# Normalising gathered token rows on GpSimd instead of ScalarE in a two-pass expert layer

## The diff under test

From the third tile of each pass on, GpSimd makes xn by `tensor_scalar` (times the scale, plus the shift), the first half of a tile behind the two gathers of a loop turn and the second half behind its two scatters. The first two tiles of a pass stay on ScalarE. There are two xn buffers instead of one, used in turn.

```diff
-        xn = sb("xn", [P, SUB, D])
+        xn = [sb(f"xn{k}", [P, SUB, D]) for k in range(2)]
...
+                def normalise(tile, s):
+
+                    a = G[tile.slot][:, s, :]
+                    if s == 0:
+                        pool.wait_ge(gath[tile.slot], tile.moved())
+                        pool.wait_ge(xt_ready, (tile + -2).done())
+                        if tile.j == 2:
+                            pool.wait_ge(xn_ready, (tile + -1).done())
+                    ins = g.tensor_scalar(xn[tile.k][:, s, 0:D - 1], a[:, 0:D - 1], a[:, D + 1:D + 2], a[:, D:D + 1], ALU.mult,
+                                          ALU.add)
+                    if s == SUB - 1:
+                        ins.then_inc(xn_ready, 1)
...
                         gather(tile + AHEAD, idx)
+                    if j + 2 < NJ:
+                        normalise(tile + 2, 0)
                     if j >= BEHIND:
                         pool.wait_ge(o_ready, (tile + -BEHIND).done())
                         scatter(tile + -BEHIND, idx)
+                    if j + 2 < NJ:
+                        normalise(tile + 2, 1)
...
                 def normalise(tile):
                     act.wait_ge(gath[tile.slot], tile.moved())
-                    if tile.j >= 1:
-                        act.wait_ge(xt_ready, (tile + -1).done())
                     for s in range(SUB):
                         g = G[tile.slot]
-                        ins = nc.scalar.activation(xn[:, s, 0:D - 1], g[:, s, 0:D - 1], ACT.Identity,
+                        ins = nc.scalar.activation(xn[tile.k][:, s, 0:D - 1], g[:, s, 0:D - 1], ACT.Identity,
                                                    bias=g[:, s, D:D + 1], scale=g[:, s, D + 1:D + 2])
                     ins.then_inc(xn_ready, 1)
...
                         x_high(tile + 1)
-                    if j + 2 < NJ:
-                        normalise(tile + 2)
                     high(tile, 1)
...
-                            ins = nc.tensor.transpose(XTP[:, s * P:(s + 1) * P], xn[:, s, :], ident[:])
+                            ins = nc.tensor.transpose(XTP[:, s * P:(s + 1) * P], xn[(tile + 1).k][:, s, :], ident[:])
...
-            v.memset(xn[:, :, D - 1:D], 1.0)
+            v.memset(xn[0][:, :, D - 1:D], 1.0)
+            v.memset(xn[1][:, :, D - 1:D], 1.0)
```

## What the kernel has to compute

```python
def _layernorm(x, axis=-1, eps=1e-05):
    m = jnp.mean(x, axis=axis, keepdims=True)
    v = jnp.var(x, axis=axis, keepdims=True)
    return (x - m) / jnp.sqrt(v + eps)

def _L0_ffn_ref(x, W1, b1, W2, b2):
    ...
    h = jnp.mod(x_flat[:, :TOP_K].sum(axis=1).astype(jnp.int32), E)
    sel = jnp.stack([h, jnp.mod(h + 1, E)], axis=1)
    def step(acc, params):
        e, W1e, b1e, W2e, b2e = params
        w = jnp.any(sel == e, axis=1).astype(x.dtype) / TOP_K
        y = jnp.maximum(x_flat @ W1e + b1e, 0.0) @ W2e + b2e
        return (acc + w[:, None] * y, None)
    ...

x = x + 0.5 * _L0_ffn_ref(_layernorm(x, axis=-1), ...)
x = x + _L0_attn_ref(_layernorm(x, axis=-1), ...)
x = x + 0.5 * _L0_ffn_ref(_layernorm(x, axis=-1), ...)
```

## The kernel as it stood

| | before |
|---|---|
| time, median of 3 | 642.98 us (642.97 to 643.74) |
| the profiled execution | 645.21 us, span 643.4 us |
| TensorE matmul, busy | 564.8 us (88%) |
| VectorE, busy | 453.8 us (71%) |
| GpSimd, busy | 361.0 us (56%) |
| ScalarE, busy | 321.9 us (50%) |
| normalisation on ScalarE, 156 instructions | 68.0 us, 489 ns each |

### One profiled run, no edit

How to read it: one execution, slowest core, us unless ns; L and a number is a source line. 1 busy time by engine, 2 the same in 40 slices (tenths; PEclk the granted TensorE clock), 3 DMA queues, 4 the chain that set the end, 5 groups by cost and what they waited for, 6 DMA issues and landing times.

```text
span 643.4 us, 15474 instructions
## 1 busy us (share of the span) xinstructions
PE 564.8 (88%) x5193; PEld 478.0 (74%) x5193; DVE 453.8 (71%) x1008; ACT 321.9 (50%) x538; POOL 361.0 (56%) x439
## 2 busy tenths in 40 slices
PE   0289699999999999994699948999999999999991
PEld 0145499999999999981477725689999999999991
DVE  6892577777777777764775789377777777777771
ACT  2365455555555555530899400255555555555540
POOL 2031767777777677641006616457776777777632
PEclk9997899999999999996999966899999999999996
DMA  9993111111122212207203270111111111221300
GB/s 242 326 228 54 38 44 52 50 50 49 46 51 44 46 33 47 43 17 196 67 1 68 67 133 1 29 39 52 50 52 44 50 55 51 47 49 29 49 14 0
DMA packets 46425, 41.88 MB, mean 65 GB/s; under 512 B 6485, under 2 KB 39595, under 8 KB 46354
## 3 DMA queue, kind: packets, MB, share of 16 engines
q1 hardware_dynamic: 35378, 21.65, 14.5%
q0 software_dynamic: 9984, 18.81, 12.0%
q10 hardware_dynamic: 992, 0.44, 0.3%
HBM read 23.93 MB, written 18.74 MB: 66 GB/s over the span
## 4 chain that ended last, share of the span: by engine, by line
PE 81%; DVE 6%; ACT 4%; DMA 3%; POOL 2%; issue 2%; SPq 2%; POOLq 0%; DVEq 0%; ACTq 0%
PE ps L735 21%; PE ps L717 11%; PE ps L737 11%; PE ps L718 10%; PE ps L719 10%; PE ps L699 3%; PE ps L753 3%; PE ps L649 2%; PE ps L798 2%; PE ps L799 2%; SPq L342 2%; DMA X<-in_L_attn_x 1%; ACT w2r L604 1%; PE ps L659 1%; PE ps L812 1%
## 5 line engine op out<-in xcount | busy, mean ns | idle before, releaser
L971 DVE SCALAR_TENSOR_TENSOR hlo<-ps,hhi 128x1024 f16<-128x1024 f32 x156 | 191.1, 1225 | 110.7 <-ACT hhi L559 110.6
L559 ACT ACTIVATE hhi<-ps 128x1024 f16<-128x1024 f32 x156 | 159.8, 1024 | 183.4 <-PE ps L719 183.4
L735 PE MATMUL ps<-w2s,hhi 128*128 x1248 | 222.1, 273 | 0.0
L737 PE MATMUL ps<-w2s,hlo 128*128 x1248 | 214.0, 219 | 0.0
L457 POOL DMA_INDIRECT G<-rows,places x156 | 154.2, 989 | 74.5 <-issue 45.1
L717 PE MATMUL ps<-xhi,w1s 128*128 128x256 f16 x624 | 170.4, 273 | 2.5 <-DVE xlo L966 2.5
L718 PE MATMUL ps<-xlo,w1s 128*128 128x256 f16 x624 | 170.3, 273 | 0.0
L719 PE MATMUL ps<-xhi,w1s 128*128 128x256 f16 x624 | 170.2, 273 | 0.0
L735 PEld LDWEIGHTS ps<-w2s,hhi 128*128 128x128 f16 x1248 | 122.1, 98 | 13.3
L737 PEld LDWEIGHTS ps<-w2s,hlo 128*128 128x128 f16 x1248 | 122.1, 98 | 1.7
L464 POOL DMA_INDIRECT x1d<-O,places x78 | 78.8, 1011 | 44.4 <-issue 31.3
(11 more groups left out here) (217 smaller groups left out, 569.9 us busy)
## 6 DMA issues: line engine op xcount, KB each, us to landing
rows<-X SPq DMA_DIRECT2D x2, 2080.0 KB, 19.6
rows<-X SPq DMA_DIRECT2D x4, 1040.0 KB, 7.3
X<-in_L_attn_x SPq DMA_DIRECT2D x8, 512.0 KB, 7.6
X<-x1d SPq DMA_DIRECT2D x8, 512.0 KB, 7.2
G<-rows,places POOLq DMA_INDIRECT x156, 2.6
w1r<-in_L_ffn_W SPq DMA_DIRECT2D x1, 2048.0 KB, 11.0
x1d<-O,places POOLq DMA_INDIRECT x78, 2.3
out<-O,places POOLq DMA_INDIRECT x78, 2.3
```

The costliest lines, as they stand in the source:

```text
L559: nc.scalar.activation(hhi[tile.k][e][:], H[e], ACT.Relu).then_inc(hi_done[e], 1)
L735: nc.tensor.matmul(Y[tile.k][:, s, :], hhi[tile.k][e][:, c, tok], w, start=first, stop=False, skip_group_check=True)
L737: ins = nc.tensor.matmul(Y[tile.k][:, s, 0:P], hlo[tile.k][e][:, c, tok], wh, start=False, stop=(e == 1 and c == CH - 1), skip_group_check ...
L971: v.scalar_tensor_tensor(out=hlo[tile.k][e][:], in0=H[e], scalar=0.0, in1=hhi[tile.k][e][:], op0=ALU.max, op1=ALU.subtract).then_inc(lo_do ...
```

## Timing with the edit

Run time went up by 6.2%.

The kernel takes 683.74 us after the change (median of 8 runs, 681.89 to 684.68), against 643.85 us before (median of 8, 642.56 to 644.82): a ratio of 1.0621, 95% interval 1.0607 to 1.0635, so 39.9 us slower. The profiled execution has a span of 680.2 us.

What follows compares the result with a forecast made beforehand. TensorE set the pace before (5.48 us a tile); GpSimd's loop, 5.20 + 0.90 = 6.10 us, would set it after. The loss of 72 x 0.62 = 45 us, taken as 42 us, gave 685 us, range 660 to 718.

Steps and rivals of the forecast that it cites:

- GpSimd has 0.28 us of slack a tile: In the expert stages, GpSimd's steady tile takes 5.48 us against 5.20 us without a wait, so 0.28 us is slack.
- The loop takes 6.10 us.: GpSimd's loop per tile with the two new passes: 5.20 + 0.90 = 6.10 us, 0.62 us over TensorE's 5.48.
- the sum: GpSimd's predicted loop time: 5.20 us plus two passes, each 0.40 us and 0.05 us for its start, makes 6.10 us.
- 72 tiles x 0.62 us, less a few us at the ends: 42 us.: Over both expert passes, 72 x 0.62 = 45 us lost; first and last tiles give back a few, leaving 42 us.
- ScalarE's relief is worth nothing: In the expert stages, taking two normalisations a tile from ScalarE lies off the path and gains nothing by itself.
- if TensorE's waits cost it clock, the time is above 710 us: In the expert stages, TensorE's waits for xn might lower its granted clock, putting the time above 710 us.
- The second xn buffer and the gathers three tiles ahead can't help against a rate.: In the expert stages, neither buffering nor early gathers spare TensorE its wait for xn each tile.
- The rival: the gaps overlap the passes, and nothing is lost.: GpSimd's 0.30 us gaps before indirect DMAs overlap the passes: loop 5.40 us, time 643 us; within 0.2% had chance 0.08.
- The opposite fear, that gaps come on top: In GpSimd's loop, gaps add to the new passes instead of overlapping them, putting the time above 710 us.

## Review

### Why the prediction was right

**The main cause.** After the change GpSimd sets the pace of both expert passes. Its turn for one tile takes 6.09 us, back to back, where TensorE needs 5.48 us. TensorE's weight loads waited 42.6 us for GpSimd's xn, in 64 of 74 tiles, and the two passes grew by 39.8 us together, as much as the time grew from 643.85 to 683.74 us. Shown by relief: with one of GpSimd's two gathers a tile left out and the new passes kept, the turn fell back to 5.48 us, TensorE was busy 160 us of 160, and the kernel took 638.25 us. (That this is some 6 us below the kernel before lies, in the profiled execution, mostly behind the last scatter and not in the passes; it was not pursued.) With the second xn buffer alone, and ScalarE normalising as before, it took 644.69 us, a ratio of 1.0004 to before.

**GpSimd has 0.28 us of slack a tile, though it is busy only 127 of 180 us.** Right, and the step that carried the forecast. It came from setting a stretch in which GpSimd ran without a wait (5.20 us a tile) beside the steady one (5.48). Of its idle time, 0.30 us before each of the four indirect DMAs of a turn comes again however late the engine is; only what the first scatter's gap has beyond that in the steady stretch (0.59 us) is slack.

**"The loop takes 6.10 us."** Measured 6.09, but by two errors that cancel. A pass takes 0.51 us, not 0.40. In return the gap from a pass to the next DMA is 0.17 us, not the 0.30 us that stands behind a DMA, though that DMA then takes 0.03 to 0.05 us longer. Net per pass: 0.03 + 0.51 + 0.17 - 0.30 + 0.04 = 0.45 us, what the sum had (0.40 + 0.05). So the rate was right by its mechanism, and its agreement to 0.01 us is luck.

**"72 tiles x 0.62 us, less a few us at the ends: 42 us."** Measured 39.9 us. In each pass the 34 turns from the third to the last with a normalisation took 204.8 and 205.0 us instead of 186.2, so 18.6 and 18.8 us more. Their mean is 6.02 us and not 6.09, because the last of them has no gathers left and takes 3.9 us. The other 2.4 us lie in the turns before and behind these.

**ScalarE's relief is worth nothing; if TensorE's waits cost it clock, the time is above 710 us.** The first is right: ScalarE's busy time fell from 322 to 266 us without gain. The second did not happen: in the stretch from 100 to 280 us the granted clock was 1.00 before and after.

**"The second xn buffer and the gathers three tiles ahead can't help against a rate."** Right for a shortfall of 0.61 us a tile, too hard for a small one. With only the first half on GpSimd the turn was 5.64 us, 0.16 us too long, which at 72 tiles would cost 11.5 us. It cost 4.3 us (648.58 us against 644.25 us for the kernel before, timed beside it): at 100 us xn was ready 3.5 us ahead of its transpose, this lead was gone only at 204 us, and TensorE waited in only 24 of 74 tiles.

**The rival: the gaps overlap the passes, and nothing is lost.** It had a piece of it: about 0.13 us of the 0.30 us gap behind a pass goes away. It needed all of the gap, on both sides of each pass. The opposite fear, that gaps come on top, did not come true: GpSimd stood idle only 4.1 us in all before the 148 new passes.

**Where the passes stand in the turn** matters a little, which the sum did not have. With both halves ahead of the scatters the kernel took 674.87 us, 9 us less: the turn was still 6.05 us, and the gain is, by the timelines, a head start of 2.7 us once in each pass and a slightly shorter turn. In the first pass TensorE first waited for GpSimd's xn at 127 us instead of 100 us.

### What to carry to other kernels

Before giving work to an engine that looks half idle, find a stretch where it runs behind and waits for nobody, and take its time per tile there. The gaps marked as issue that are left in that stretch count as its own time (here 0.30 us before each indirect DMA); what a gap has beyond them in the steady stretch is slack, though it too is marked as issue. Moving work to an engine whose slack is shorter than the work costs the shortfall on every tile once what lies ready ahead is used up, while a small shortfall in a short loop is partly paid from that lead.

### What the runs showed of the hardware

The idle time before an indirect DMA on GpSimd depends on what ran before it: 0.30 us behind another indirect DMA, 0.17 us behind an arithmetic pass, with the DMA itself 1.02 us instead of 0.99 (gather) and 1.06 instead of 1.01 (scatter).

A GpSimd pass grows when VectorE's residual add (two float32 inputs in SBUF) runs beside it. After the change, in the timelines of VectorE and of GpSimd:

```profile
126.30 0.49 DVE L994 TENSOR_TENSOR O<-G,b2t 128x128 f32<-128x128 f32 x2
```

```profile
126.53 0.58 POOL L477 TENSOR_SCALAR xn<-G 128x127 f32<-128x127 f32 x1
...
129.68 0.48 POOL L477 TENSOR_SCALAR xn<-G 128x127 f32<-128x127 f32 x1
```

The pass that overlaps the add took 0.58 us, the one that doesn't 0.48. Over the whole changed kernel the 62 single passes that overlapped such an add took 0.55 us on average (0.50 to 0.69) and the 74 that didn't 0.48 (0.47 to 0.50). With one gather a tile left out the passes kept their places behind the gathers and behind the scatters, but no add ran beside them: the mean of a pass fell from 511 to 468 ns, and none took more than 497. The Trainium skill, SBUF — State Buffer, section "Who interferes with whom", says that a VectorE instruction with two SBUF inputs contends with a GpSimd instruction that reads SBUF. The trace agrees in direction, at 0.07 us a pass on average here; no run changes the overlap alone.
